# The last item's first feed-forward half in two passes of 384 and 128 tokens

### Which function is being tuned?

```python
h = layernorm(x, gamma1, beta1)
Q, K, V = split_heads(h @ Wq + bq), split_heads(h @ Wk + bk), split_heads(h @ Wv + bv)
attn = jax.nn.softmax(jnp.where(causal, Q @ K.T / np.sqrt(D_HEAD), -jnp.inf), axis=-1)
x1 = x + merge_heads(attn @ V) @ Wo + bo
h2 = layernorm(x1, gamma2, beta2)
ff = jax.nn.gelu(h2 @ W1 + b1, approximate=False) @ W2 + b2
x2 = x1 + ff
return x + g * (x2 - x)
```

### Which lines change?

The last item's chain is no longer ahead of `feed_1`. `feed_last` works through the 16 turns twice: first over the 384 tokens of the first three tiles, with the three parts of the chain that TensorE has ahead of turns 1, 3 and 8, in the two score banks; then over the last 128 tokens, four turns to a bank, in the two banks that the chain used. VectorE has its parts of the chain after the split of turns 0, 2, 3, 4 and 7. The second half starts with the first three tiles, and its last tile waits for the second pass. The diff, without the declarations of the four new semaphores and the lines that drop `last_item` from the functions of the other items:

```diff
+EARLY_T = (TT - 1) * P
+LAST_TURNS = {1: TAIL_CTX, 3: TAIL_W, 8: TAIL_H2}
+LAST_ROWS = {0: TAIL_CTX, 2: TAIL_W, 3: TAIL_ROWS, 4: TAIL_ROWS + 1, 7: TAIL_H2}
...
# ScalarE
+            def feed_last(f):
                 for j in range(FJ):
+                    if LAST_TURNS.get(j) == TAIL_CTX:
+                        high(B, ("ctx", TT - 1))
+                    if LAST_TURNS.get(j) == TAIL_H2:
+                        high(B, ("h2", TT - 1))
+                    act.wait_ge(f1_filled, FJ * f + j + 1)
+                    if j >= 2:
+                        act.wait_ge(g_low, FJ * f + j - 1)
+                    act.activation(probs[:, j % 2, 0:EARLY_T], score_ps[j % 2][:, 0:EARLY_T], ACT.Gelu,
+                                   bias=b_1[:, j:j + 1], scale=inv_s1).then_inc(gelu_done, 1)
+                for q in range(FJ // TT):
+                    act.wait_ge(last_filled, q + 1)
+                    if q < 2:
+                        act.wait_ge(g_low, FJ * (f + 1) - 1 + q)
+                    else:
+                        act.wait_ge(last_low, q - 1)
+                    for n in range(TT):
+                        j, cols = TT * q + n, slice(n * P, (n + 1) * P)
+                        act.activation(probs[:, q % 2, cols], trans_ps[q % 2][:, cols], ACT.Gelu, bias=b_1[:, j:j + 1],
+                                       scale=inv_s1).then_inc(last_gelu, 1)
...
-            high(B, ("ctx", TT - 1))
-            high(B, ("h2", TT - 1))
-            feed_1(B - 1, last_item=True)
+            feed_last(B - 1)
...
# TensorE
+            def hidden(ps, j, tokens):
+                for k in range(DK):
+                    for n, (ws, hs) in enumerate(((w1_hi, h2_hi), (w1_hi, h2_lo), (w1_lo, h2_hi))):
+                        last = pe.matmul(ps, ws[:, k, j * P:(j + 1) * P], hs[:, k, tokens], start=(k == 0 and n == 0),
+                                         stop=(k == DK - 1 and n == 2), skip_group_check=True)
+                return last
+
+            def feed_last(f):
+
+                pe.wait_ge(p_low, NG * B)
+                pe.wait_ge(maxed, NU * B)
+                pe.wait_ge(side_low, side(f, ("h2", TT - 2)) + 1)
+                for j in range(FJ):
+                    if j in LAST_TURNS:
+                        tail_step(B, LAST_TURNS[j])
+                    if j >= 2:
+                        pe.wait_ge(gelu_done, FJ * f + j - 1)
+                    hidden(score_ps[j % 2][:, 0:EARLY_T], j, slice(0, EARLY_T)).then_inc(f1_filled, 1)
+                pe.wait_ge(side_low, side(B, ("h2", TT - 1)) + 1)
+                pe.wait_ge(out_ready, TT * f + 1)
+                pe.wait_ge(att_ready, TT * B)
+                for q in range(FJ // TT):
+                    if q >= 2:
+                        pe.wait_ge(last_gelu, TT * (q - 1))
+                    for n in range(TT):
+                        last = hidden(trans_ps[q % 2][:, n * P:(n + 1) * P], TT * q + n, slice(EARLY_T, T))
+                    last.then_inc(last_filled, 1)
...
-            for j in range(QKV):
-                tail_step(B, j)
-            feed_1(B - 1, last_item=True)
+            feed_last(B - 1)
             for t in range(TT):
+                if t == TT - 1:
+                    pe.wait_ge(last_low, FJ // TT)
                 for n in range(F_MMS):
                     feed_2(B - 1, t, n)
...
# VectorE
+            def feed_last(f):
+                for j in range(FJ):
+                    dve.wait_ge(gelu_done, FJ * f + j + 1)
+                    rows = probs[:, j % 2, 0:EARLY_T]
+                    dve.tensor_scalar(g_hi[:, j, 0:EARLY_T], rows, scale[:, 4:5], None, ALU.mult).then_inc(g_high, 1)
+                    dve.wait_ge(g_high, FJ * f + j + 1)
+                    dve.scalar_tensor_tensor(g_lo[:, j, 0:EARLY_T], rows, scale[:, 4:5], g_hi[:, j, 0:EARLY_T],
+                                             ALU.mult, ALU.subtract).then_inc(g_low, 1)
+                    if j in LAST_ROWS:
+                        tail_step(B, LAST_ROWS[j])
+                for q in range(FJ // TT):
+                    js = slice(TT * q, TT * (q + 1))
+                    rows = probs[:, q % 2].rearrange("p (n t) -> p n t", n=TT)
+                    dve.wait_ge(last_gelu, TT * (q + 1))
+                    dve.tensor_scalar(g_hi[:, js, EARLY_T:], rows, scale[:, 4:5], None, ALU.mult).then_inc(last_high, 1)
+                    dve.wait_ge(last_high, q + 1)
+                    dve.scalar_tensor_tensor(g_lo[:, js, EARLY_T:], rows, scale[:, 4:5], g_hi[:, js, EARLY_T:],
+                                             ALU.mult, ALU.subtract).then_inc(last_low, 1)
...
-            for j in range(QKV):
-                tail_step(B, j)
-            feed_1(B - 1, last_item=True)
+            feed_last(B - 1)
```

More of the change, by code:

```diff
@@ L302, in build @@
         f1_filled, gelu_done, g_high, g_low = sem("f1_filled"), sem("gelu_done"), sem("g_high"), sem("g_low")
+        last_filled, last_gelu = sem("last_filled"), sem("last_gelu")
+        last_high, last_low = sem("last_high"), sem("last_low")
         f2_filled, out_ready, stored = sem("f2_filled"), sem("out_ready"), sem("stored")
@@ L601, in project, with feed_1 @@
                         square_1(SQUARE_1[j])
-            def feed_1(f, last_item=False):
+            def feed_last(f):
                 for j in range(FJ):
-                    if j in Z_TURN and not last_item:
+                    if LAST_TURNS.get(j) == TAIL_CTX:
[17 more added lines that the diff above has]
+                                       scale=inv_s1).then_inc(last_gelu, 1)
+            def feed_1(f):
+                for j in range(FJ):
+                    if j in Z_TURN:
                         z_rows_high(f + 1, Z_TURN[j])
@@ L814, in feed_1 @@
                     ps = hidden_bank(j)
-                    if not last_item:
-                        ahead(f + 1, j, False)
+                    ahead(f + 1, j, False)
                     if j >= 2:
@@ L1099, in split_low, with hidden_parts @@
                                          ALU.mult, ALU.subtract).then_inc(low_split, 1)
-            def hidden_parts(f, j, last_item):
+            def feed_last(f):
+                for j in range(FJ):
+                    dve.wait_ge(gelu_done, FJ * f + j + 1)
[14 more added lines that the diff above has]
+                                             ALU.mult, ALU.subtract).then_inc(last_low, 1)
+            def hidden_parts(f, j):
                 dve.wait_ge(gelu_done, FJ * f + j + 1)
-                if j == 0 and not last_item:
+                if j == 0:
                     dve.wait_ge(stacked, 16 * STACK_DMAS * (f + 2))
@@ L1109, in hidden_parts, with feed_1 @@
                                          ALU.mult, ALU.subtract).then_inc(g_low, 1)
-            def feed_1(f, last_item=False):
+            def feed_1(f):
                 for j in range(FJ + 1):
-                    if j < FJ and not last_item:
+                    if j < FJ:
                         reads(f + 1, j)
                     if j > 0:
[L1116 to L1119, removed]
+                        hidden_parts(f, j - 1)
+                        z_rows(f + 1, Z_STATS.get(j - 1), Z_NORM.get(j - 1))
+                    if j < FJ:
                         z_low(f + 1, j)
```

### What does the profiler show before the change?

One profiled execution on the slowest core, in us unless ns is written; L12 is line 12 of the kernel. 1 busy time (PEld: TensorE's weight loads), 2 busy tenths in 40 slices (PEclk: granted clock), 3 DMA queues, 4 the chain that ended last, 5 costly groups with the idle time before them and its releaser, 6 DMA issues.

```text
span 2739.0 us, 50572 instructions
## 1 busy us (share of the span) xinstructions
PE 2626.4 (96%) x19262; PEld 1428.2 (52%) x19262; DVE 1931.7 (71%) x4271; ACT 1410.9 (52%) x2339; POOL 648.9 (24%) x1310
## 2 busy tenths in 40 slices
PE   8768999999999999999999999999999999999989
PEld 5644555545555554555545455554555555455544
DVE  4677768677685877768587776867778686776852
ACT  4374654637365462645546364563736556373641
POOL 2232221313222131312213132221313213132220
PEclk9579999999999999999999999999999999999999
DMA  5302121120312113030210303112030211203000
GB/s 178 88 29 64 31 67 35 39 63 17 78 32 62 32 32 73 22 78 25 69 33 25 78 25 73 30 50 52 25 78 25 70 32 45 57 25 70 25 16 16
DMA packets 209537, 134.38 MB, mean 49 GB/s; under 512 B 86928, under 2 KB 179088, under 8 KB 208784
## 3 DMA queue, kind: packets, MB, share of 16 engines
q1 hardware_dynamic: 207168, 130.10, 18.9%
q10 hardware_dynamic: 2128, 1.06, 0.2%
HBM read 46.69 MB, written 16.78 MB: 23 GB/s over the span
## 4 chain that ended last, share of the span: by engine, by line
PE 85%; DVE 9%; ACT 2%; issue 2%; POOL 1%; DMA 0%; SPq 0%; POOLq 0%; ACTq 0%; DVEq 0%
PE dense L825 23%; PE dense L839 19%; PE score L795 17%; PE dense L852 5%; PE trans L745 4%; PE value L912 3%; PE score L884 3%; DVE pt_lo L1037 2%; DVE score L1156 2%; PE score L890 2%; PE trans L852 2%; PE trans L825 2%; PE value L914 1%; PE dense L726 1%; PE score L895 1%
## 5 line engine op out<-in xcount | busy, mean ns | idle before, releaser
L620 ACT ACTIVATE probs<-trans,small 128x512 f32<-128x512 f32 (+1 forms) x704 | 518.3, 738 | 361.4 <-PE trans L745 310.9
L1037 DVE TENSOR_TENSOR pt_lo<-probs,pt_hi 128x512 f16<-128x512 f32 (+1 forms) x704 | 491.4, 700 | 237.4 <-PE value L914 196.3
L839 PE MATMUL dense<-w_hi,g_all 128*128 128x512 f16 x2048 | 650.0, 380 | 2.5 <-DVE out_sb L1188 2.5
L496 POOL TENSOR_SCALAR_AFFINE_SELECT probs<-probs 128x128 f32<-128x128 f32 (+2 forms) x704 | 292.2, 416 | 1049.6 <-ACT probs L620 1047.4
L610 ACT ACTIVATE probs<-dense,b,small 128x512 f32<-128x512 f32 x240 | 186.5, 777 | 488.5 <-PE dense L825 488.5
L572 ACT ACTIVATE pt_hi<-probs 128x512 f16<-128x512 f32 (+1 forms) x704 | 408.8, 581 | 18.6 <-POOL probs L496 11.6
L839 PE MATMUL dense<-w_lo,g_all 128*128 128x512 f16 x1024 | 388.5, 379 | 0.0
L825 PE MATMUL dense<-h_hi,w_hi 128*128 128x512 f16 x960 | 365.0, 380 | 1.4 <-DVE h_lo L1024 1.4
L825 PE MATMUL dense<-h_lo,w_hi 128*128 128x512 f16 x960 | 364.9, 380 | 0.0
L825 PE MATMUL dense<-h_hi,w_lo 128*128 128x512 f16 x960 | 364.8, 380 | 0.0
L1156 DVE CUSTOM_DVE_ANT_0 score<-score,mask_wide 128x512 f32<-128x512 f32 (+1 forms) x512 | 317.5, 633 | 43.2 <-PE score L884 41.5
(11 more groups left out here) (185 smaller groups left out, 3969.7 us busy)
## 6 DMA issues: line engine op xcount, KB each, us to landing
stacks<-g_all SPq DMA_DIRECT2D x360, 128.0 KB, 2.4
xn<-in_x SPq DMA_DIRECT2D x64, 256.0 KB, 2.9
out<-out_sb SPq DMA_DIRECT2D x64, 256.0 KB, 2.0
base<-in_x SPq DMA_DIRECT2D x60, 256.0 KB, 2.9
g_all<-in_L_cond_W SPq DMA_DIRECT2D x4, 2048.0 KB, 10.8
stacks<-w_hi SPq DMA_DIRECT2D x24, 128.0 KB, 2.3
stacks<-max_rows SPq DMA_DIRECT2D x128, 4.0 KB, 1.8
base<-in_x ACTq DMA_DIRECT2D x2, 512.0 KB, 5.3
```

Of the source, the lines that this page charges most:

```text
L496: pool.affine_select(out=own, in_=own, compare_op=ALU.is_ge, fill=0.0, base=0, pattern=[[0, heads], [1, P]], channel_multiplier=-1).then_i ...
L620: act.activation(probs[:, g % 3, 0:width], trans_ps[g % 2][:, 0:width], ACT.Exp, bias=log_p, scale=exp_scale).then_inc(exp_done, 1)
L839: mm = pe.matmul(ff_ps[:], gsrc[:, j, t * P:(t + 1) * P], wsrc[:, j], start=(n == 0), stop=(n == F_MMS - 1))
L1037: dve.tensor_tensor(pt_lo[:, g % 2, 0:width], probs[:, g % 3, 0:width], pt_hi[:, g % 3, 0:width], ALU.subtract).then_inc(p_low, 1)
```

### What were the times without the change?

| what | value |
|---|---|
| time, median of 3 | 2737.17 us (2735.8 to 2737.76) |
| profiled execution, its own time | 2740.75 us |
| profiled execution, span | 2739.0 us |
| PE busy | 2626.4 us (96%) |
| DVE busy | 1931.7 us (71%) |
| ACT busy | 1410.9 us (52%) |
| POOL busy | 648.9 us (24%) |
| share of PE in the chain that ended last | 85% |
| mean granted clock of TensorE | 0.979 |

### What did the forecast say?

Bound: TensorE standing still for the last tile's chain. Passes 31.1 and 11.0, context turn 0.6, projection 2.6, second turn 0.6, waits 0.4 make 46.3 instead of 59.5 us: 13.2 off, predicted 2724.0 us, range 2721.5 to 2728.0.

### Did it help?

Run time stayed within half a per cent, down by 0.47%.

| | before | after |
|---|---|---|
| median, five executions each | 2737.76 us (2735.80 to 2737.98) | 2725.10 us (2722.95 to 2726.08) |
| ratio | | 0.9953, interval 0.9939 to 0.9968 |
| profiled execution, its own time and span | 2740.75, 2739.0 us | 2722.95, 2721.2 us |
| PE busy | 2626.4 us (96%) | 2618.6 us (96%) |
| mean granted clock of TensorE | 0.979 | 0.982 |

The changed kernel is 12.7 us faster by the medians, where 13.2 had been predicted. The profiled execution of the kernel before, at 2740.75 us, lies outside the range of its five timed executions.

The account below looks back on a forecast made before the run.

Parts of the forecast that it names:

- What bounds the stage: End of attention to second half: TensorE, the only engine with much work, stands still for the last token tile's chain.
- The price of the two passes: Feed-forward hidden layer: sixteen turns of three quarters of the columns 31.1 us, then 192 matmuls of 128 columns 11.0 us.
- The strongest way to no gain: Narrow pass: weight loads not hidden, 108 ns per matmul, 9.7 us more, clock fall costs 2.5; ends at 2736.2 us; held unlikely.
- That the hidden layer's turns 3 to 7 cover the norm: First pass: turns 3 to 7, 9.7 us, cover the roughly 8 us from the projection's end to the normalised rows.
- That the clock would not fall: Stage after attention: with TensorE busy throughout, no fall of the clock expected.
- What the fall had cost before: Old stage: 2.5 of the 44.0 us of hidden-layer matmuls are clock; projection 4.46 us, 2.6 at full clock.
- the old stage: Kernel before, from the end of attention through the feed-forward's hidden layer: 59.5 us, of which 44.0 are hidden-layer matmuls.
- The new stage: Changed kernel, same stretch: 45.9 us of TensorE work plus 0.4 us for small waits, 46.3 us.
- the 0.4 us allowed for waits: Changed kernel's stage: allowance of 0.4 us for small waits, added to 45.9 us.
- The unchanged second half: Feed-forward's second half, after the stage: unchanged by the edit.

Follow-up runs that it names:

- the second: Kernel before and changed kernel measured once more, no edit: changed kernel 2724.21 us, ratio 0.9953; kernel before 2735.53 and 2736.53 us, one execution each.
- the second trace of the kernel before: The kernel before profiled again, no edit: 2735.53 us in one execution, stage 57.5 us.

### Why the prediction held

The main cause is that TensorE no longer stands still while the last token tile's attention output is projected, added and normalised: its four waits there, 9.4 us together, are filled with hidden-layer matmuls of the three tiles before. In the stage between the last value matmul of attention and the first matmul of the second feed-forward half, the kernel before took 57.5, 57.6 and 59.6 us in three traces, the changed kernel 45.4 us in both of its own. Of the last tile's chain TensorE does three short steps: it transposes the context rows, multiplies the output projection, and transposes the normalised rows. Against the kernel before's 57.5 us the difference of 12.1 us is made up of (the parts are rounded):

| part | us | from |
|---|---|---|
| four waits of TensorE in the chain (1.17, 1.48, 5.31, 1.42) | 9.4 | the same trace of the kernel before |
| slower clock behind the long wait (hidden matmuls 43.64 to 41.61 us, transpose of the normalised rows 1.13 to 0.67) | 2.5 | the kernel before with those waits filled by idle matmuls |
| the ends of the three short steps no longer waited for (0.64 to 0.44, 2.78 to 2.59, 0.67 to 0.44) | 0.6 | the steps at full clock, alone and between other matmuls |
| hidden layer in 384 and 128 instead of 512 columns (41.93 for 41.61 us) | -0.3 | changed kernel |

**What bounds the stage** was right: TensorE's waits on a chain of other engines. With the chain put back ahead of the two passes the kernel took 2735.1 us, 10 us more than with it among them, and three of TensorE's four waits came back (1.2, 1.5 and 5.3 us). The split in two by itself saves the fourth, 1.4 us; against the kernel before that version's ratio was 0.9996, with an interval of 0.9987 to 1.0005.

**The price of the two passes** was predicted at 31.1 and 11.0 us and measured at 31.2 and 10.7. The strongest way to no gain, weight loads that would not be hidden behind 128 columns, so that each matmul costs 108 ns, did not come about: 192 matmuls, each with a load of its own, took 10.72 us, 55.8 ns each. The Trainium skill, "TensorE: Matmul & The Clock Gate", under "Wait — 56ns, not 53.3ns?", gives 55.6 ns from start to start of back-to-back matmuls of 128 columns at the full clock, and 106.7 ns at half of it; the trace agrees with the first.

**That the hidden layer's turns 3 to 7 cover the norm** was right, with room: from the projection's end to the normalised rows it took 7.3 us, where roughly 8 had been allowed; the rows were ready at 2644.2 us, and TensorE transposed them at 2646.7. How much hangs on it an earlier transpose showed: with the normalised rows transposed ahead of turn 4 and not of turn 8, TensorE waited 5.2 us, lost 3.1 us more by the clock, and the kernel took 2732.8 us, 7.7 of the 12.7 us given back.

**That the clock would not fall** was right: the granted clock was 1.00 in every stretch of the stage. What the fall had cost before was the term that was mis-sized. The prediction took 59.5 us for the old stage, from one trace, with a projection of 4.46 us. In the two other traces of the same kernel the projection took 2.78 us, and the stage was 2.0 us shorter: the fall of the clock costs about 2.5 us in those and about 4.5 in the first. That first trace was of an execution of 2740.75 us, 3.6 us above the median that the prediction subtracted from. The new stage was mis-sized in the same direction, 46.3 us for 45.4: the 0.4 us allowed for waits were not needed, and each transpose took 0.44 us and not 0.6. Against the two other traces the old stage was 2.0 us too long and the new one 0.9, so the errors cancelled in part. The stages of single traces put the gain at 12.1 to 14.2 us, the medians at 12.7 in the first comparison and 13.1 in the second. That the predicted 13.2 us came within 0.5 us of the measured 12.7 is therefore partly luck: the waits and the passes were sized right, the price of the clock was taken from one execution. Which share of the executions has the shorter stage, three traces do not show.

**The unchanged second half** was right: from its first matmul to the end 47.7 us before and 47.8 after. The 3.7 us by which the first two traces differ ahead of the stage belong to the execution and not to the change. 2.3 us of them are there by 292 us, and all traces of the five kernel versions begin the second half of the first item between 290.0 and 292.3 us; what moves that start-up time stays open. The rest, to within 0.2 us, came at 1751 us, where the clock fell in that trace of the kernel before (0.83 over 10 us) and in neither of its two other traces.

### What carries over to other kernels?

Work that a serial chain does not need can stand in its waits even if it has to be cut from a larger piece: here three quarters of a layer's columns were free to run, and cutting them off cost 0.3 us where the waits were 9.4. Count the distance in pieces of the covering work and leave room, since arriving too early costs the wait and then the clock as well (5.2 and 3.1 us here). Before a sum is built on the clock of one trace, take a second trace of the same kernel: the waits repeat to a few hundredths of a microsecond, what the clock does in them does not, and here that was worth 2.0 us of a stage of 57.5.

### What did the runs show of the hardware?

In the same kernel with the same waits (1.17 and 1.5 us of idle time, the four matmuls that transpose the context rows between them) the granted clock was 0.76 from 2634 to 2636 us and 0.70 from 2636 to 2640, in the projection, in one execution, and stayed at 1.00 there in two others, where it fell only at the end of the wait of 5.3 us (0.50 and 0.60 from 2640 to 2644). The same execution had a fall at 1751 us behind waits of at most 1.1 us each, 0.83 over 10 us, where the two others and the changed kernel stayed at 1.00; it came out 1.6 us later there. The Trainium skill, "TensorE: Matmul & The Clock Gate", under "What's actually happening", calls the number of slow matmuls at a kernel's start variable from run to run; these traces show that the slow stretches in the middle of a kernel vary from execution to execution too.

Idle matmuls of 512 columns that write to a bank nobody reads kept the clock at 1.00 and did not lengthen the chain: up to the transpose of the normalised rows every step of it began at the same distance from the one before as in the second trace of the kernel before, to 0.02 us, and the kernel became 2.8 us faster by the medians (ratio 0.9990, interval 0.9982 to 0.9999) at the cost of 39 matmuls.

One of VectorE's 16 scalings of 384 columns took 1.00 us, where their median is 0.42. In the timeline of the changed kernel (start us, us, engine, line, operation) it lies beside an addition of GpSimd:

```profile
2639.12 1.27 POOL L477 TENSOR_TENSOR att<-att,b_row 128x512 f32<-128x512 f32 x1
...
2639.60 1.00 DVE L1159 TENSOR_SCALAR g_all<-probs,scale 128x384 f16<-128x384 f32 x1 [1.91 <-ACT probs L619]
```

It ends 0.2 us after the addition does, and the kernel with the earlier transpose shows the same 1.00 us at the same place. The Trainium skill, "SBUF — State Buffer", under "Who interferes with whom", says that VectorE's scaling can take a port pair which it shares with GpSimd, and that the one that starts second is blocked until the other is done; the two traces fit that in the order of the ends, but the 0.2 us are less than the 0.4 us that such a scaling takes alone, so they do not show that it was blocked from its start. It cost nothing here, as TensorE came 2.5 us after the rows were ready.
